# Toeplitz tiles read from memory as one run of 2496 floats per partition instead of four runs of 576

**Profile.** One profiled execution on the slowest core, in us unless ns is written; L12 is line 12 of the kernel. 1 busy time (PEld: TensorE's weight loads), 2 busy tenths in 40 slices (PEclk: granted clock), 3 DMA queues, 4 the chain that ended last, 5 costly groups with the idle time before them and its releaser, 6 DMA issues.

```text
span 408.3 us, 6064 instructions; the slowest of 8 cores (398.1 to 408.3 us)
## 1 busy us (share of the span) xinstructions
PE 359.4 (88%) x2020; PEld 241.6 (59%) x2020; DVE 197.5 (48%) x582; ACT 185.1 (45%) x543; POOL 147.8 (36%) x263
## 2 busy tenths in 40 slices
PE   0124759999999999999999999999999879999996
PEld 0123544445444444477777777777777668777773
DVE  5942422245455463467666767676676734002001
ACT  3102020156988887455665666566666625000000
POOL 6273062066656535076445362627170000000000
PEclk9999999999999999999999999999999989999999
DMA  7958677999884511415504142332329980000000
GB/s 176 303 129 191 115 151 211 285 305 295 284 291 142 210 42 30 177 11 197 192 15 166 45 126 81 107 101 60 148 96 288 312 335 2 0 0 26 1 0 26
DMA packets 22144, 57.90 MB, mean 142 GB/s; under 512 B 2433, under 2 KB 11458, under 8 KB 19554
## 3 DMA queue, kind: packets, MB, share of 16 engines
q1 hardware_dynamic: 15906, 35.96, 30.1%
q0 software_dynamic: 5600, 19.43, 14.0%
q10 hardware_dynamic: 608, 2.13, 1.8%
HBM read 56.91 MB, written 0.61 MB: 141 GB/s over the span
## 4 chain that ended last, share of the span: by engine, by line
PE 47%; DMA 6%; POOL 2%; issue 1%; DVE 1%; POOLq 1%; ACT 0%
PE bank L848 14%; PE bank L834 12%; PE bank L810 11%; DMA wqkv<-in_v_rows,v_idx 6%; PE bank L819 6%; PE bank L836 3%; PE bank L820 1%; POOL keys L709 1%; PE bank L790 1%; PE bank L856 0%; POOL wqkv L691 0%; PE bank L798 0%; POOLq L1093 0%; POOLq L704 0%; ACT sm_t L927 0%
## 5 line engine op out<-in xcount | busy, mean ns | idle before, releaser
L765 PE MATMUL bank<-wqkv,keys 128*128 128x512 f32 x192 | 86.1, 593 | 0.6 <-ACT keys L367 0.6
L834 PE MATMUL bank<-pt_t,wqkv 128*128 128x128 f32 x512 | 68.7, 278 | 4.7 <-DMA wqkv<-in_v_rows,v_idx 4.7
L810 PE MATMUL bank<-keys,q 128*128 128x512 f32 x128 | 66.5, 603 | 0.0
L834 PEld LDWEIGHTS bank<-pt_t,wqkv 128*128 128x128 f32 x512 | 63.0, 194 | 5.8 <-issue 5.0
L927 ACT ACTIVATE sm_t<-sm_t,nm_t 128x544 f32<-128x544 f32 x64 | 47.9, 748 | 38.4 <-DVE nm_t L1009 38.1
L935 ACT ACTIVATE pt_t<-bank 128x512 f32<-128x512 f32 x64 | 37.7, 589 | 59.1 <-PE bank L820 58.8
L709 POOL COPY keys<-wqkv 128x256 f32 x112 | 43.1, 434 | 56.6 <-issue 56.6
L765 PEld LDWEIGHTS bank<-wqkv,keys 128*128 128x128 f32 x192 | 34.8, 190 | 36.2 <-issue 36.2
L848 PE MATMUL bank<-wqkv,q 128*128 128x512 f32 x128 | 55.6, 595 | 0.0
L819 PEld LDWEIGHTS bank<-ident,sm_t 128*128 128x128 f32 x256 | 31.7, 141 | 34.4 <-issue 31.6
L1004 DVE CUSTOM_DVE_ANT_0 sm_t<-bank,rope,fmax_t 128x512 f32<-128x512 f32 x64 | 47.6, 744 | 5.5 <-PE bank L810 5.3
(11 more groups left out here) (153 smaller groups left out, 438.7 us busy)
## 6 DMA issues: line engine op xcount, KB each, us to landing
wqkv<-in_wqkv SPq DMA_DIRECT2D x10, 1024.0 KB, 6.4
wqkv<-in_k_pages SPq DMA_DIRECT2D x8, 1024.0 KB, 11.0
wqkv<-in_wo SPq DMA_DIRECT2D x8, 1024.0 KB, 23.0
q<-kpad SPq DMA_DIRECT2D x4, 576.0 KB, 10.0
wqkv<-kpad SPq DMA_DIRECT2D x4, 576.0 KB, 11.2
wqkv<-in_wqkv ACTq DMA_DIRECT2D x2, 1024.0 KB, 12.8
wqkv<-in_wb_t SPq DMA_DIRECT2D x1, 1024.0 KB, 16.4
keys<-in_xr SPq DMA_DIRECT2D x1, 512.0 KB, 5.7
```

The costliest lines, as they stand in the source:

```text
L765: last = pe.matmul(pJ[u % len(pJ)].rearrange("p g d -> p (g d)"), m.x2t[:, t, c], weights[:, n % W_RING, c], start=(c == 0), stop=(c == LC ...
L810: pe.matmul(pS[i % 2][:], q_of(b, g), kg[b % K_RING][:, :, g], start=True, stop=True).then_inc(scored, 1)
L834: pe.matmul(out, vg[:, b % 2, c, D * g:D * (g + 1)], pt[:, j, P * c:P * (c + 1)], start=(c == 0), stop=False)
```

**Starting point.**

| | before |
|---|---|
| three runs | 469.0, 409.74, 469.8 us |
| the profiled execution | 410.09 us, span of its slowest core (core 6) 408.3 us |
| spans of the 8 cores | 398.1 to 408.3 us |
| TensorE busy | 359.4 us, 88% |
| VectorE, ScalarE, GpSimd busy | 48%, 45%, 36% |
| moved by DMA | 57.90 MB in 22144 packets |

**Reference program.**

```python
x = x + _L0(x, ...)   # y = irfft(rfft(u, 2L) * rfft(K, 2L))[:L] + u * D, masked by length
x = x + _L1(x, ...)   # dense layer with LoRA adapters
x = x + _L2(x, ...)   # attention over 512 paged cached keys and 32 new ones, 32 heads, 8 of keys
x = x + _L3(x, ...)   # 32 x 32 mixing matrix chosen by condition
```

**Change tried.** The source of a tile load becomes one contiguous run per partition, across four rows of `kpad` with the zeros between them. The tile in the on-chip memory takes the same layout: its row step goes from 576 to 640 floats, and it grows from 2304 to 2560 floats per partition. A load moves 624 KB instead of 576, in 64 runs of 9984 bytes instead of 256 of 2304. The copies and the matmuls read the same number of elements as before, at the new step.

```diff
-    n_toep = CG * (L + HP)
+    row = PADK + L
+    n_toep = CG * row
+    n_run = n_toep - (PADK - HP)
...
     toep_src = [bass.AP(tensor=io["kpad"], offset=CG * g * (PADK + L) + 1,
-                        ap=[[1, HP], [PADK + L, CG], [1, L + HP]]) for g in range(NG)]
+                        ap=[[1, HP], [1, n_run]]) for g in range(NG)]
...
-            sp.dma_start(toep[g % RING][0:HP], toep_src[g]).then_inc(toep_in[g % RING], 16)
+            rows = toep[g % RING].rearrange("p j n -> p (j n)")
+            sp.dma_start(rows[0:HP, 0:n_run], toep_src[g]).then_inc(toep_in[g % RING], 16)
```

**Outcome.** Change in run time: +0.96%.

| | before | after |
|---|---|---|
| runs compared | 409.74, 410.23 us | 414.01 to 414.6 us (four) |
| ratio after / before | 1 | 1.0096, 95% interval 1.0073 to 1.0119 |
| span of the slowest core in the profile | 408.3 us | 412.2 us (core 7) |
| spans of the 8 cores | 398.1 to 408.3 us | 404.1 to 412.2 us |
| packets, bytes by DMA | 22144, 57.90 MB | 20608, 58.29 MB |

The change makes the kernel slower by 0.96%, about 4 us.

What follows compares the result with a forecast made beforehand. The prediction took the transfers to bound the kernel where the change acts. A saving of 0.4 us for each of eight tiles, 3.4 us, was to bring 409.7 us to about 406.5, between 402.5 and 411.5.

Steps and rivals of the forecast that it cites:

- I take it for a cost of each piece: In the tile loads: 50 ns too much per 2304-byte piece, booked as fixed; 4 pieces an engine instead of 16.
- the gain of 0.4 us a tile: In the tile loads: a tile takes 2.3 us instead of 2.7, in spite of 8% more bytes.
- The rival: In the tile loads: cost goes with bytes, 8% of 2.8 us for eight tiles, about 411.5 us; no chance of its own.
- The loads bound the front: In the convolution: copies wait for tile loads, 2.76 and 3.2 us a tile; VectorE and TensorE idle.
- the two batches are chained through the stores: Between tile batches: SyncE issues the second only after the later kernel rows' stores, waiting up to 11.2 us.
- what the front loses or gains goes through to the end: Behind the front: TensorE is 94% busy and the last convolution releases weight loads, so all that follows moves up.
- TensorE's part of a tile: In the convolution: about as little as a copy's 1.22 to 1.45 us, so TensorE idles between tiles.
- the price of a tile was counted eight times: Over both chained batches: the 0.4 us saved per tile counts for each of eight tiles, 3.4 us.

**Why the prediction was wrong.**

I forecast 406.5 us, from 409.7, and measured were 414.3 us: 0.96% slower (interval 0.73 to 1.19%) instead of 0.8% faster, and outside the range of 402.5 to 411.5.

**The main cause.** The eight tiles of Toeplitz matrices are loaded in two batches of four, and each load writes 64 of the 128 partitions. That holds it near 207 GB/s, whatever the length of its pieces. The longer run carries 8.3% more bytes (624 KB against 576), so a tile takes 3.08 us instead of 2.84, and the last tile of a batch slips behind a fetch of TensorE's program, which costs about as much again. With the long run cut back to 2304 floats the kernel took 0.9983 of the time of before (0.9953 to 1.0013), and with the 2496 floats read as four short runs it took 1.0106 (1.0077 to 1.0134). So the loss comes and goes with the bytes, part of it by way of the fetch; with the number of pieces it does not.

**The step that failed: "I take it for a cost of each piece".** A piece is one contiguous run, one packet of a DMA engine. The prediction worked out that a piece of 2304 bytes takes 170 ns at the rate of the tile loads and 120 at the rate of the weight and page loads, and booked the 50 ns as a fixed cost, to be paid 4 times instead of 16. From that one came the gain of 0.4 us a tile. The packets of the trace show 180 ns for a piece of 2304 bytes and 773 ns for one of 9984: in proportion to the bytes. The fastest of them take 93 and 374 ns, half of it. The prediction had the evidence against its own step: page loads in 1024-byte pieces ran at the high rate of 289 GB/s, where a cost of 50 ns a piece would have hurt them most. The packets of the kernel before show such a piece at 46 ns in all, less than the cost that was booked.

**What makes it the partitions, and not the place read.** Read from separate rows of another array, the loads kept 205 and 207 GB/s in the two batches and 770 ns. Written to all 128 partitions instead, with the same bytes from the same place, they rose to 223 and 260 GB/s and their pieces took nearly the time of the fastest (217 ns for 4992 bytes, 189 at the least). With both changed the rate was 276 and 324 GB/s. The Trainium skill states this limit, in "SBUF — State Buffer", section "Door 1: The DMA port swizzle (why `[64,N]` ≈ `[32,N]`)": partitions 0 to 63 reach only 8 of the 16 ports through which DMA writes, for at most about 218 GB/s. The trace agrees, with 207 GB/s, and the rule alone would have priced the change at 8% more time per tile.

**The rival had the direction and half the size.** The other side named in the prediction was that the cost goes with the bytes, from the place read or from filling 64 partitions, for 411.5 us. It was the second of the two. It fell short because 8% was not all: the last tile of a batch came later by more than its bytes. Tile 7 followed tile 6 after 4.26 us instead of 3.05 (mean of 8 cores), and tile 3 followed tile 2 after 3.79 instead of 2.69. About 0.25 us of each is bytes. The rest is one fetch of 16 KB of TensorE's program, 1.3 us long: with tiles 2.84 us apart, the data of tile 7 were through as it began (within 0.3 us, on seven of the eight cores), and with tiles 3.08 us apart the last completion stood behind it, so that on all eight the copy of the tile began 1.06 to 1.17 us after the fetch had ended. (Tile 3 stood behind its batch's fetch on five of the eight.) With 128 TensorE instructions put in ahead of the convolutions the fetch fell elsewhere, and that step was 3.12 us. The Trainium skill's page "DMA: Bandwidth & Descriptors", section "Queues, rings and completion order", says that a DMA engine takes turns between the queues that have work for it and drains a whole packet of one before it switches. The trace is in keeping with it, since the completion of tile 7 comes only at the end of the fetch's 1.34 us; a packet of the page can hold several descriptors, so it need not be what the profile counts as one.

**The sum as it came out** (mean of 8 cores, up to the first projection): bytes, six steps inside batches at 0.25, 1.5 us; the rest of what the batches took longer, the two late completions, 1.7 us; 0.3 given back between the batches; the start of the first tile 0.2; and 1.2 us between the last tile and the projections. Together 4.3 us; the first projection starts 4.4 us later. In that last stretch the granted clock of TensorE was lower. On core 5, where it was 1.00 before, the stretch took 2.0 us more; the first row is before and the second one after (stretch, busy times by engine, clock, DMA share, GB/s).

```profile
53.24:68.11 14.87, 12.38 (x72) 6.68 (x73) 4.58 (x6) 1.78 (x5) 5.17 (x8) 1.00 0.74 245
```

```profile
57.29:74.17 16.88, 14.03 (x72) 7.36 (x73) 4.95 (x6) 1.78 (x5) 3.55 (x4) 0.90 0.72 240
```

Over the 8 cores the mean clock of this stretch went from 0.94 to 0.84: part of it ran at 1.2 GHz, the lower level, instead of 2.4. On core 5 TensorE had waited 3.80 us for the last tile, where it was 2.12 before. The three kernels in which the last tile comes late (the changed one, the one with four short runs, the one that reads from another array) take 17.2 to 17.4 us for this stretch; before, with the bytes of before, and with the fetch moved it takes 15.6 to 16.2. So the stretch goes with the late tile. That the longer wait is what brought the lower clock is argued from the order of the two, not shown by a run.

**What was right.** The loads bound the front; the two batches are chained through the stores (waits of 11.2 and 11.9 us); and what the front loses or gains goes through to the end, 4.4 us at the first projection and 3.9 in the span of the slowest core. TensorE's part of a tile was 1.94 us on the slowest core, more than the 1.22 to 1.45 us of a copy that the prediction gave it, but still less than the step. The structure of the sum held but for its factor: the price of a tile was counted eight times, and only the six steps inside the batches paid it. One wrong price turned its sign.

**What to carry to other kernels.**

When a transfer runs below the rate of others in the same kernel, find out what it shares before pricing its pieces: if small pieces elsewhere run at the full rate, the piece is not the cost. The load here, of 64 partitions in pieces of 2304 bytes, gained nothing from fewer and longer ones, and the bytes added to make a run contiguous were paid in full. A chain that just fits between two periodic events (here the program's fetches) can lose in one step five times what the change itself adds to it (1.2 us instead of 0.25).

**What the runs showed of the hardware.**

- In loads of 64 partitions the median piece took twice the time of the fastest, at every length: 180 and 93 ns for 2304 bytes, 773 and 374 for 9984. The tiles moved at 207 GB/s, or 203 in a stretch of the slowest core.
- A load of 128 partitions from overlapping rows of an 80 KB array moved 223 and 260 GB/s, and from separate rows 276 and 324 GB/s (one trace of each, on two chips). With 64 partitions the place made no difference (207 and 207 GB/s from the small array, 205 and 207 from separate rows).
- TensorE's program is fetched in packets of 16 KB, one for about 256 of its instructions, 0.9 to 1.5 us each while tiles moved, and a data transfer's completion can stand behind one. 32 idle 32x32 matmuls moved where that happens.
